# A two-layer kernel: retention's first six batches in one loop, and the row scatters of the second routed layer behind a wait

## The chip, the cores and the metric

The kernel runs on one core of a Trainium2 chip. The metric is the device time of one execution in microseconds. Five engines work beside each other, each through its own program: TensorE (PE, with its weight loads as PEld), VectorE (DVE), ScalarE (ACT), GpSimd (POOL), and SyncE (SP), which here only issues DMAs. They meet at semaphores, and nothing else orders them. Every wait and every increment is written by hand in the source; no scheduler moves anything.

## The reference

The input is x, 8 batches of 256 tokens of width 128 (2048 tokens in 16 tiles of 128). Two layers follow each other, each the sum of an attention-like part and a routed part over the same normalised input:

```python
xn = _layernorm(x)
x = x + _L0_attn_ref(xn, ...) + _L0_ffn_ref(xn, ...)   # state-space scan; 8 experts pick 512 tokens each
xn = _layernorm(x)
x = x + _L1_attn_ref(xn, ...) + _L1_ffn_ref(xn, ...)   # retention; each token picks 2 of 16 experts
```

The change lies in the second layer. Its retention and its routed part are:

```python
q, k, v = (einsum('bshd,hde->bshe', xh, W) for W in (Wq, Wk, Wv))      # 8 heads of width 16
scores = einsum('bnhd,bmhd->bhnm', q, k) * D[None]                      # D: causal decay gamma ** (n - m)
ret = einsum('bhnm,bmhd->bnhd', scores, v)
ret = (ret - mean) * rsqrt(var + EPS) * gn_w + gn_b                     # per head
out = (gated * sigmoid(gated) + ret) @ W2,   gated = x @ W1

topv, topi = top_k(softmax(x @ Wr + br), 2)                             # routed part
y_e = relu(x @ W1[e] + b1[e]) @ W2[e] + b2[e];   out = sum of topv * y_e over the two experts
```

## The kernel before, in words

**The second layer's stages.** After the first layer and a second normalisation, PE multiplies each token by the key, value and routing weights. DVE then works out the routing: for each token its two experts, and for each (token, choice) pair a row number in a DRAM table of 48 slots of 128 rows, sorted by expert. In the meantime PE does the gate and the retention states. Then three things run beside each other:

- *Retention*, batch by batch, on PE, DVE and ACT. For batch b: PE `project(b)` writes queries and keys to PSUM bank 4 (L1180, 4 matmuls); ACT `qk_out(b)` copies them out (L1564, L1566) and raises `qk_sb`; DVE `query_decay(b)` (L678) scales the queries, raises `qd_sb` and so frees bank 4; PE `scores(b)` (L1194, x32 in the trace) writes banks 0 to 3 and raises `s_ready` four times; DVE `decay(b, j)` (L685, four a batch) multiplies by the decay into `pm` (buffers `hbuf` and `zbuf` in turn) and raises `pm_ready`; ACT `values_out(b)` (L1574, L1575) brings the values; PE `retain(b)` (L1219, L1223) multiplies by the values and raises `r_ps`; ACT `ret_out(b)` (L1581) copies out and raises `r_free`. PE's order is scores of one batch, projection of the next, retain of the one before.
- *The scatters*, on POOL. For choice w = 0, then 1, POOL copies the weights (and for w = 1 the row numbers) into the rows (L1818, L1820) and issues 16 indirect DMAs, one a tile (L1822), which write 128 rows each to their slots in DRAM (`slots_in`). Each raises `scattered` by 16.
- *SP*, which waits for all 32 scatters (`scattered` at 33 x 16, with the zeroing before them) and for `qk_ps` at 8, then loads the first eight slot tiles into `xs` (L860) and issues three DMAs of the bias rows `b2p` (L868).

After the last batch PE, ACT and DVE normalise per head, multiply by the output weights and add the result to the sum (L725, four of them).

**The slot loop.** For slots 0 to 47: PE turns the rows (`turn_x`, L1321), multiplies by the slot's expert (`up`, L1330; bias L1342; `down`, L1344); DVE copies the expert's weights (L742, L743), does half of the relu (L751) and scales (L760); POOL scatters the result (L1830). PE's first `turn_x` waits for DVE's last attention sum, for the resident weights, for slot tile 0 and for all three rows of `b2p` (`ld_bp` at 48). Eight slots are unrolled, then a loop of eight slots a pass follows.

**Where the loops of retention stood.** On PE and DVE batches 0 and 1 are unrolled, batches 2 to 5 run in a loop of two batches a pass (two passes), and batches 6 and 7 are unrolled again. On ACT the loop of `qk_out(b)`, `ret_out(b - 2)`, `values_out(b)` runs over b = 2 to 7, three passes. A wait that has no meaning for the first two batches is left out in the unrolled part by `if later(b, 2)`. PE's `hidden_bias` (L1239) turns the hidden biases through bank 5 after `project(2)`; ACT copies them out (L1601, `b1t`) before it enters its loop.

Of the kernel before, what the change touches and what calls it, by code (L numbers as in the profile page):

```python
# [67 lines left out]
def layer_pair(nc, x, cf, mask_d, bits_i, bits_f, cols, conv_t, w_up1, w_up2, w_ll, a_log, a_log_t, w_down,  # L68
               wr0, w1_0, w2_0, b2_0, wq, wk, wv, wg, wo, wr1, br1, w1_1, w2_1, b_1, out):
    ctx = ExitStack()  # L70
    with ctx:
# [232 lines left out]
        def _(dve):  # L304
# [368 lines left out]
            def query_decay(b, par):  # L673

                dve.wait_ge(S["qk_sb"], b + 1)
                if later(b, 2):
                    dve.wait_ge(S["r_ps"], b - 1)
                V.tensor_tensor(qd[:, par, :], bank[4][:, P:L], qdec, ALU.mult).then_inc(S["qd_sb"], 1)  # L678

            def decay(b, par, j):  # L680

                dve.wait_ge(S["s_ready"], b * 4 + (j + 1))
                if later(b, 2):
                    dve.wait_ge(S["r_ps"], b - 1)
                V.tensor_tensor(pm[par][:, j, :, :, :], bank[j][:, :].rearrange("p (r c n) -> p r c n", r=2, c=2),  # L685
                                maskd[:, 2 * j:2 * j + 2, None, 0:P].broadcast_to([P, 2, 2, P]), ALU.mult).then_inc(S["pm_ready"], 1)
# [3 lines left out]
            query_decay(0, 0)  # L690
            for b in range(2):
                for j in range(4):
                    decay(b, b, j)
                    if b == 0 and j < 2:
                        states(j)
                query_decay(b + 1, 1 - b)
            with dve.Fori(0, NB // 2 - 2) as i:
                for par in range(2):
                    for j in range(4):
                        decay(i * 2 + (2 + par), par, j)  # L700
                    query_decay(i * 2 + (3 + par), 1 - par)
            for par in range(2):
# [68 lines left out]
        def _(sp):  # L771
# [93 lines left out]
            sp.wait_ge(S["b_split"], 1)  # L865
            sp.wait_ge(S["r_ps"], NB)
            for part, src in enumerate((bhi, bmid, blo)):
# [20 lines left out]
        def _(pe):  # L888
# [319 lines left out]
            def retain(b, par):  # L1208

                pe.wait_ge(S["pm_ready"], b * 4 + 4)  # L1210
                pe.wait_ge(S["qd_sb"], b + 1)
                pe.wait_ge(S["vs_sb"], b + 1)
                if later(b, 2):
                    pe.wait_ge(S["r_free"], b - 1)
                o = bank[6 + par]
                for c in range(2):
                    for r in range(2):
                        for j in range(4):
                            pe.matmul(o[32 * j:32 * j + 32, c * P:(c + 1) * P],  # L1219
                                      vmb[:, par, c, j, 2 * r:2 * r + 2, :].rearrange("p q d -> p (q d)"),  # L1220
                                      pm[par][:, j, r, c, :], start=(c == 0 and r == 0), stop=False, skip_group_check=True)
                for j in range(4):
                    m = pe.matmul(o[32 * j:32 * j + 32, P:L], smb[:, par, 32 * j:32 * j + 32], qd[:, par, :],  # L1223
                                  start=False, stop=True, skip_group_check=True)
                m.then_inc(S["r_ps"], 1)
# [16 lines left out]
            def centred(q):  # L1242

                pe.wait_ge(S["r_free"], 2 * q + 2)
                if q == 0:
# [15 lines left out]
            def spread(q):  # L1261

                pe.wait_ge(S["rstd_x"], q + 1)
                if q == 1:
                    pe.wait_ge(S["r_free"], NB)
                for r in range(4):
# [7 lines left out]
            scores(0, 0)  # L1274
            choices()
            project(1)
            scores(1, 1)
            retain(0, 0)
            project(2)
            hidden_bias()  # L1280
            with pe.Fori(0, NB // 2 - 2) as i:
                for par in range(2):
                    b = i * 2 + (2 + par)
                    scores(b, par)
                    project(i * 2 + (3 + par))
                    retain(i * 2 + (1 + par), 1 - par)
            scores(NB - 2, 0)
            project(NB - 1)
            retain(NB - 3, 1)
            scores(NB - 1, 1)  # L1290
# [60 lines left out]
        def _(act):  # L1351
# [217 lines left out]
            def values_out(b, par):  # L1569

                if later(b, 2):
                    act.wait_ge(S["r_ps"], b - 1)
                act.sem_inc(S["act_past"], 1)
# [4 lines left out]
            def ret_out(b, par):  # L1578
                act.wait_ge(S["r_ps"], b + 1)
                act.sem_inc(S["act_past"], 1)  # L1580
                nc.scalar.activation(retT[:, bass.ds(b * L, L)], bank[6 + par][:, 0:L], ACT.Copy).then_inc(S["r_free"], 1)  # L1581
# [27 lines left out]
            def square(q):  # L1609
                act.wait_ge(S["gc_ready"], q + 1)  # L1610
                act.wait_ge(S["r_ps"], NB - 1)
                nc.scalar.activation(hbuf[:, 1, q, :], bank[C_BANK[q]][:, :], ACT.Square).then_inc(S["gsq_ready"], 1)
# [47 lines left out]
        def _(pool):  # L1660
            link = Chain(pool, S["pool_link"])

            for name, n in (("psd_free", 4), ("ab_free", 8), ("p_ready", 2), ("y_free", 1), ("p_free", 8), ("dn_evac", 1), ("dn_ready", 2),
                            ):
# [149 lines left out]

            pool.wait_ge(S["scattered"], 16)
            for w in range(2):
                pool.wait_ge(S["scattered"], (1 + w * NT) * 16)
# [92 lines left out]
```

## Time and profile before

| | us |
|---|---|
| median of 3 runs (lowest, highest) | 717.78 (715.1, 720.55) |
| the profiled execution | 715.15 |
| its span | 713.2 |
| PE busy | 560.6 (79%) |
| DVE busy | 512.2 (72%) |
| ACT busy | 327.4 (46%) |
| POOL busy | 439.8 (62%) |

Busy time is summed over stages of very different kind, so the shares say little about the stretch in question, which is some 60 us long: retention from 531 to 572 us, per-head normalisation and output projection to 586 us, the slot loop from there to about 700 us. The page splits the span into 40 slices of 17.8 us. The chain of waits follows the work that ended last backwards; a "timeline" lists instructions in order of time, and gives behind each one in brackets how long its engine stood idle before it and what released it. The granted clock is the share of TensorE's full speed, 1.00 or 0.50.

### The profile page before, as it was taken

The numbers are of one execution on the slowest core, as the hardware profiler recorded it, in microseconds if no ns is written. First come the engines' busy times: TensorE is split into PE (matmuls) and PEld (weight loads), VectorE is DVE, ScalarE is ACT, GpSimd is POOL, SyncE is SP. The second block draws the span as 40 slices with busy tenths as digits, with TensorE's granted clock in tenths as the row PEclk, the third lists the DMA queues.
The fourth block names the chain that finished last, engine by engine and source line by source line (L and its number), as shares of the span: only waits on it lengthen the run. The fifth ranks groups of instructions, "written<-read, shape, count | busy, mean of one in ns | idle before, by whom it ended". The sixth has DMA issues, their size and how long they took to land.

```text
span 713.2 us, 12987 instructions
## 1 busy us (share of the span) xinstructions
PE 560.6 (79%) x3431; PEld 414.6 (58%) x3432; DVE 512.2 (72%) x1220; ACT 327.4 (46%) x792; POOL 439.8 (62%) x545
## 2 busy tenths in 40 slices
PE   3598956998999899899677797804638979999990
PEld 3433424766677576666564575703326669999990
DVE  7666499999899999999995622447465556655653
ACT  1733495766467566747322242301714534443330
POOL 3200077999999999989876877770127623444441
PEclk9999987999999999999896999955857989999996
DMA  7999000000000000003002345569301111211105
GB/s 230 184 300 284 5 0 0 2 1 0 2 1 0 0 0 0 0 0 118 0 9 94 89 138 158 155 200 355 143 5 54 47 50 37 57 52 55 46 23 177
DMA packets 59208, 54.80 MB, mean 77 GB/s; under 512 B 7775, under 2 KB 46198, under 8 KB 59040
## 3 DMA queue, kind: packets, MB, share of 16 engines
q1 hardware_dynamic: 53776, 42.56, 19.9%
q0 software_dynamic: 5392, 11.76, 6.2%
q8 instruction: 18, 0.29, 0.2%
q14 instruction: 22, 0.18, 0.1%
HBM read 34.22 MB, written 21.12 MB: 78 GB/s over the span
## 4 chain that ended last, share of the span: by engine, by line
PE 44%; DVE 23%; POOL 12%; ACT 8%; issue 8%; DMA 3%; DVEq 1%; SPq 1%; ACTq 0%; POOLq 0%
PE bank L1344 7%; DVE arena L512 7%; PE bank L1330 6%; PE bank L1043 5%; POOL expert_rows L1782 4%; PE bank L1045 4%; PE bank L1013 4%; POOL bd L1729 3%; DVE arena L475 2%; PE bank L948 2%; PE bank L983 2%; POOL arena L1741 2%; PE bank L1194 2%; DVE bn L314 1%; DMA xnw<-expert_rows 1%
## 5 line engine op out<-in xcount | busy, mean ns | idle before, releaser
L512 DVE TENSOR_TENSOR_SCAN arena<-bank,arena 128x256 f32<-128x256 f32 x256 | 160.8, 667 | 5.3 <-issue 5.3
L1484 ACT ACTIVATE arena<-delta,nega 128x256 f32<-128x256 f32 (+1 forms) x256 | 107.6, 499 | 7.6 <-DVE delta L464 5.7
L1741 POOL TENSOR_TENSOR arena<-arena 128x256 f32<-128x256 f32 x128 | 98.1, 771 | 19.2 <-DVE arena L475 14.1
L1043 PE MATMUL bank<-bd,xnw 128*128 128x258 f32 x256 | 84.6, 413 | 14.5 <-DVE arena L512 12.1
L1830 POOL DMA_INDIRECT pair_rows<-w1b,xnT x48 | 49.6, 1033 | 73.7 <-DVE w1b L760 65.2
L1013 PE MATMUL bank<-arena,ident 128*128 128x256 f32 x256 | 79.3, 394 | 9.1 <-POOL arena L1741 5.6
L475 DVE SCALAR_TENSOR_TENSOR arena<-arena,inva,bank 128x256 f32<-128x256 f32 x192 | 82.5, 456 | 0.0
L1720 POOL TENSOR_TENSOR bd<-cfs,btok 128x258 f32<-128x258 f32 x128 | 79.2, 639 | 0.0
L1045 PE MATMUL bank<-bd,xnw 128*128 128x256 f32 x256 | 78.0, 387 | 0.0
L1043 PEld LDWEIGHTS bank<-bd,xnw 128*128 128x128 f32 x256 | 44.5, 193 | 38.0 <-DVE arena L512 19.6
L1467 ACT ACTIVATE hbuf<-bank,inva 128x256 f32<-128x256 f32 x64 | 26.7, 469 | 75.7 <-PE bank L1031 75.6
L1344 PE MATMUL bank<-arena,hbuf 128*128 x384 | 55.6, 288 | 0.0
L1013 PEld LDWEIGHTS bank<-arena,ident 128*128 128x128 f32 x256 | 44.0, 195 | 17.7 <-POOL arena L1741 9.0
L1045 PEld LDWEIGHTS bank<-bd,xnw 128*128 128x128 f32 x256 | 49.8, 195 | 7.6
L1330 PE MATMUL bank<-xsT,xm 128*128 128x128 f32 x384 | 51.0, 276 | 0.6 <-DVE b1s L743 0.5
L1738 POOL TENSOR_TENSOR arena<-arena,hbuf 128x256 f32<-128x256 f32 x64 | 49.2, 769 | 0.9 <-DVE arena L475 0.8
L1344 PEld LDWEIGHTS bank<-arena,hbuf 128*128 128x128 f32 x384 | 46.5, 191 | 3.2
L1330 PEld LDWEIGHTS bank<-xsT,xm 128*128 128x128 f32 x384 | 46.6, 192 | 1.3 <-DVE b1s L743 1.1
L1782 POOL DMA_INDIRECT expert_rows<-gate,zbuf x32 | 39.2, 1225 | 10.5 <-issue 9.4
L742 DVE COPY xm<-bd 128x512 f32 x48 | 20.5, 428 | 31.4 <-issue 27.5
L1693 POOL COPY hbuf<-xm 128x512 f32<-128x512 f32 (+1 forms) x8 | 4.8, 610 | 59.0 <-ACT gate L1411 59.0
L1645 ACT ACTIVATE xsT<-bank 128x128 f32<-128x128 f32 x48 | 13.2, 277 | 58.0 <-PE bank L1321 58.0
(282 smaller groups left out, 1118.3 us busy)
## 6 DMA issues: line engine op xcount, KB each, us to landing
expert_rows<-bd SPq DMA_DIRECT2D x8, 1024.0 KB, 9.8
bd<-in_w SPq DMA_DIRECT2D x4, 1024.0 KB, 13.4
arena<-in_w SPq DMA_DIRECT2D x4, 1024.0 KB, 14.1
slots_in<-bd POOLq DMA_DIRECT2D x1, 3120.0 KB, 24.0
xnT<-slots_in SPq DMA_DIRECT2D x48, 65.0 KB, 1.8
bd<-in_w SPq DMA_DIRECT2D x8, 256.0 KB, 4.1
acc<-in_x SPq DMA_DIRECT2D x4, 256.0 KB, 3.3
arena<-in_cf SPq DMA_DIRECT2D x1, 1024.0 KB
```

Source lines behind the costliest of these rows:

```text
L475: m = V.scalar_tensor_tensor(out=zb[:, s % 8, r, :], in0=zb[:, s % 8, r, :], scalar=inva[:, h, n:n + 1], in1=c_bank(n2)[:, r * L:(r + 1) * ...
L512: m = V.tensor_tensor_scan(zb[:, s % 8, r, :], dw_bank(par, s)[:, r * L:(r + 1) * L], abar[:, s % 8, r, :], 0.0, ALU.add, ALU.mult)
L1013: pe.matmul(Y[:, h * L:(h + 1) * L], ident[:, :], zb[:, s % 8, 0, :], start=(s == 0), stop=(s == 15), skip_group_check=True).then_inc(S["p ...
L1043: pe.matmul(o[:, :, 0:P + 1], xT[:, par, 0, h * P:(h + 1) * P], bd[:, par, 0, 2 * n2:2 * n2 + 2, :], start=True, stop=False, skip_group_ch ...
L1045: pe.matmul(o[:, :, P:L], xT[:, par, 1, h * P:(h + 1) * P], bd[:, par, 1, 2 * n2:2 * n2 + 2, 0:P], start=False, stop=True, skip_group_chec ...
L1330: m = pe.matmul(bank[2 * (u % 2) + c // 2][:, c % 2 * P:(c % 2 + 1) * P], w1s[:, u % 2, c * P:(c + 1) * P], xsT[:, u % 2, :], start=True, ...
L1344: m = pe.matmul(bank[6 + u % 2][:, 0:P], hT[:, u % 2, c * P:(c + 1) * P], w2r[:, bass.ds(e, 1), c, :], start=False, stop=(c == HC - 1))
L1484: m = nc.scalar.activation(abar[:, s % 8, r, :], delta[:, h, bass.ds(b * L, L)], ACT.Exp, scale=negs[:, h, n:n + 1])
L1720: m = nc.gpsimd.tensor_tensor(bd[:, par, c, n, :], bid[:, None, :].broadcast_to([P, 2, P + 1]), btok[:, par, c, n, None].broadcast_to([P, ...
L1741: nc.gpsimd.tensor_tensor(zb[:, s % 8, 0, :], zb[:, s % 8, 0, :], zb[:, s % 8, 1, :], ALU.add).then_inc(S["q_ready"], 1)
L1782: nc.gpsimd.indirect_dma_start(out=moe[e], out_offset=bass.IndirectOffsetOnAxis(ap=idx[:, 4 * e + q:4 * e + q + 1], axis=0), in_=ye[:, e % ...
L1830: nc.gpsimd.indirect_dma_start(out=yd, out_offset=bass.IndirectOffsetOnAxis(ap=xs[:, u, P:P + 1].bitcast(I32), axis=0), in_=ys[:, u % 4, : ...
```

## The change

POOL's increments at the start now raise `r_ps` and `r_free` by two, and every threshold on them rises by two. So the waits of the first two batches hold trivially, and batches 0 and 1 can run through the same loop body as 2 to 5. PE's loop and DVE's loop then cover batches 0 to 5 in three passes. On DVE `query_decay(0)` and the two `states` come first, then the loop; on PE `hidden_bias` moves ahead of `project(1)`, and `project(2)` comes between `scores(1)` and `retain(0)`. POOL gets two more waits ahead of its first scatter: `qk_sb` at 3 and `pm_ready` at 8.

```diff
             def query_decay(b, par):
                 dve.wait_ge(S["qk_sb"], b + 1)
-                if later(b, 2):
-                    dve.wait_ge(S["r_ps"], b - 1)
+                dve.wait_ge(S["r_ps"], b + 1)
...
             query_decay(0, 0)
-            for b in range(2):
-                for j in range(4):
-                    decay(b, b, j)
-                    if b == 0 and j < 2:
-                        states(j)
-                query_decay(b + 1, 1 - b)
-            with dve.Fori(0, NB // 2 - 2) as i:
+            for j in range(2):
+                states(j)
+            with dve.Fori(0, NB // 2 - 1) as i:
                 for par in range(2):
                     for j in range(4):
-                        decay(i * 2 + (2 + par), par, j)
-                    query_decay(i * 2 + (3 + par), 1 - par)
+                        decay(i * 2 + par, par, j)
+                    query_decay(i * 2 + (1 + par), 1 - par)
...
             choices()
+            hidden_bias()
             project(1)
-            scores(1, 1)
-            retain(0, 0)
-            project(2)
-            hidden_bias()
-            with pe.Fori(0, NB // 2 - 2) as i:
+            with pe.Fori(0, NB // 2 - 1) as i:
                 for par in range(2):
-                    b = i * 2 + (2 + par)
-                    scores(b, par)
-                    project(i * 2 + (3 + par))
-                    retain(i * 2 + (1 + par), 1 - par)
-            scores(NB - 2, 0)
-            project(NB - 1)
-            retain(NB - 3, 1)
+                    scores(i * 2 + (1 + par), 1 - par)
+                    project(i * 2 + (2 + par))
+                    retain(i * 2 + par, par)
             scores(NB - 1, 1)
             retain(NB - 2, 0)
...
-            for name, n in (("psd_free", 4), ..., ("dn_ready", 2),
+            for name, n in (("psd_free", 4), ..., ("dn_ready", 2), ("r_ps", 2), ("r_free", 2),
...
             pool.wait_ge(S["scattered"], 16)
+            pool.wait_ge(S["qk_sb"], 3)
+            pool.wait_ge(S["pm_ready"], 8)
             for w in range(2):
                 pool.wait_ge(S["scattered"], (1 + w * NT) * 16)
                 link(nc.gpsimd.tensor_copy(xnw[:, :, P + 1], mx8[:, :, w]))
```

The first place is PE between the choice counts (L1169 before) and its retention loop. The names are PSUM bank and operands; `xnT,z2p` is a projection, `xm,w1b` the scores, `hbuf,xm` and `xm` the retain, `ident,w2b` the hidden bias. Before:

```order
L1180 MATMUL bank<-xnT,z2p 128x256 [waits qd_sb]
L1180 MATMUL bank<-xnT,z2p 128x256
L1194 MATMUL bank<-xm,w1b 128x128 [waits pm_ready,qk_sb]
L1194 MATMUL bank<-xm,w1b 128x128 x15
L1219 MATMUL bank<-hbuf,xm 32x128 [waits vs_sb,qd_sb,pm_ready]
L1219 MATMUL bank<-hbuf,xm 32x128 x15
L1223 MATMUL bank<-xm 32x128 x4
L1180 MATMUL bank<-xnT,z2p 128x256 [waits qd_sb]
L1180 MATMUL bank<-xnT,z2p 128x256
L1239 MATMUL bank<-ident,w2b 128x16 [waits ld_b,dve_done]
L1239 MATMUL bank<-ident,w2b 128x16 x3
L1281 UNCONDITIONAL_BRANCH
```

And with the change, where the same lines have other numbers (L1232 is the hidden bias, L1174 the projection, L1188 the scores, L1212 and L1216 the retain):

```order
L1232 MATMUL bank<-ident,w2b 128x16 [waits ld_b,dve_done]
L1232 MATMUL bank<-ident,w2b 128x16 x3
L1174 MATMUL bank<-xnT,z2p 128x256 [waits qd_sb]
L1174 MATMUL bank<-xnT,z2p 128x256
L1271 UNCONDITIONAL_BRANCH
L1271 ISA
L1181 ISA [waits qk_sb]
L1188 MATMUL bank<-xm,w1b 128x128 [waits pm_ready]
L1188 MATMUL bank<-xm,w1b 128x128 x15
L1174 ISA [waits qd_sb]
L1174 MATMUL bank<-xnT,z2p 128x256 x2
L1204 ISA
```

The hidden bias stands ahead of the projection of batch 1, the branch into the loop comes right behind that projection, and inside the loop the next projection follows the scores directly, with the retain after it.

The second place is POOL from the end of the bias split (`ccur`) to the end of the scatters. Before:

```order
L1812 CAST ccur<-delta 16x128 [waits pool_link]
L1818 COPY xnw<-mx 128x16 [waits pool_link,scattered]
L1822 DMA slots_in<-xnw,slot 6144x130 [waits pool_link]
L1822 DMA slots_in<-xnw,slot 6144x130 x15
L1818 COPY xnw<-mx 128x16 [waits scattered]
L1820 COPY xnw<-tok 128x16 [waits pool_link]
```

With the change:

```order
L1798 CAST ccur<-delta 16x128 [waits pool_link]
L1806 COPY xnw<-mx 128x16 [waits pool_link,pm_ready,scattered,qk_sb]
L1810 DMA slots_in<-xnw,slot 6144x130 [waits pool_link]
L1810 DMA slots_in<-xnw,slot 6144x130 x15
L1806 COPY xnw<-mx 128x16 [waits scattered]
L1808 COPY xnw<-tok 128x16 [waits pool_link]
```

Nothing moves here; the first copy alone carries the two new waits.

## Rows read from the trace of the kernel before

**Rows 1.** Chain that ended last: start us, us, what ran.

```profile
535.50 2.09 PE bank L1194 x32
...
541.05 0.36 PE bank L1239 x4
...
543.01 1.72 PE bank L1194 x32
...
548.19 1.21 PE bank L1194 x32
...
551.91 1.29 PE bank L1194 x32
```

**Rows 2.** Waits of SP: instruction, releaser, us, times, longest.

```profile
SPq L860 <- DMA slots_in<-xnw,slot: 14.6, 1, 14.6
```

**Rows 3.** Timeline, 574 to 590: start, us, engine, instruction [idle before <-releaser].

```profile
574.16 0.96 POOL L1822 DMA_INDIRECT slots_in<-xnw,slot  x1 [0.30 <-issue]
...
576.45 3.69 SPq L860 DMA_DIRECT2D xnT<-slots_in  x8
...
581.56 0.93 SPq L868 DMA_DIRECT2D zbuf<-ccur  x1
...
584.40 2.02 DVE L725 TENSOR_TENSOR acc<-acc,bank 128x512 f32<-128x512 f32 x3
...
586.47 0.44 PE L1321 MATMUL bank<-ident,xnT 128*128 128x128 f32 x2 [0.78 <-DVE acc L725]
...
587.44 1.16 PE L1330 MATMUL bank<-xsT,xm 128*128 128x128 f32 x8 [0.53 <-DVE b1s L743]
```

**Rows 4.** DMA issues from 576 to 584: count, KB each, us to landing.

```profile
zbuf<-ccur SPq DMA_DIRECT2D x1, 4.0 KB, 2.1
```

**Rows 5.** Timeline of POOL, start of the scatters.

```profile
532.19 0.21 POOL L1818 COPY xnw<-mx 128x16 f32<-128x16 f32 x1 [0.23 <-POOL ccur L1812]
532.89 1.04 POOL L1822 DMA_INDIRECT slots_in<-xnw,slot  x1 [0.49 <-POOL xnw L1818]
```

**Rows 6.** Groups by line, busy us and mean ns, then idle: POOL from 532 to 576.

```profile
L1822 POOL DMA_INDIRECT slots_in<-xnw,slot x32 | 30.9, 965 | 9.9 <-issue 9.1 <-POOL xnw L1818 0.5 <-POOL xnw L1820 0.3
```

**Rows 7.** Timeline, 529 to 552, of PE, DVE and ACT.

```profile
531.92 2.05 PE L1180 MATMUL bank<-xnT,z2p 128*128 128x256 f32 x4 [10.75 <-DVE xm L678]
...
534.08 1.27 DVE L685 TENSOR_TENSOR hbuf<-bank,delta 128x512 f32<-128x512 f32 x2
534.09 0.38 ACT L1564 ACTIVATE w1b<-bank 128x256 f32<-128x256 f32 x1 [14.26 <-PE bank L1180]
...
537.59 2.48 DVE L685 TENSOR_TENSOR zbuf<-bank,delta 128x512 f32<-128x512 f32 x4 [2.03 <-PE bank L1194]
...
541.77 0.38 ACT L1564 ACTIVATE w1b<-bank 128x256 f32<-128x256 f32 x1
...
542.05 0.83 ACT L1566 ACTIVATE xm<-bank,parity 128x256 f32<-128x256 f32 x2
...
549.29 1.13 PE L1180 MATMUL bank<-xnT,z2p 128*128 x4
```

**Rows 8.** PE by half microseconds: us, busy (x), granted clock, DMA share, GB/s.

```profile
540.00:540.50 0.50, 0.50 (x3) 0.94 0.00 0
...
543.50:544.00 0.50, 0.50 (x19) 0.50 0.14 42
...
576.00:576.50 0.50, 0.04 (x1) 0.50 0.00 0
...
581.00:581.50 0.50, 0.50 (x6) 0.98 0.40 111
```

**Rows 9.** Timeline of PE, 599 to 612, from unrolled slots into the loop.

```profile
600.93 1.16 PE L1344 MATMUL bank<-arena,hbuf 128*128 x8
601.92 0.27 PE L1321 MATMUL bank<-ident,xnT 128*128 128x128 f32 x1
```

**Rows 10.** The page, part 5, same columns: the slot loop's scatters.

```profile
L1830 POOL DMA_INDIRECT pair_rows<-w1b,xnT x48 | 49.6, 1033 | 73.7 <-DVE w1b L760 65.2
```

More of the change, by code:

```diff
@@ L682, in decay @@
                 dve.wait_ge(S["s_ready"], b * 4 + (j + 1))
-                if later(b, 2):
-                    dve.wait_ge(S["r_ps"], b - 1)
+                dve.wait_ge(S["r_ps"], b + 1)
                 V.tensor_tensor(pm[par][:, j, :, :, :], bank[j][:, :].rearrange("p (r c n) -> p r c n", r=2, c=2),
@@ L865, in _ @@
             sp.wait_ge(S["b_split"], 1)
-            sp.wait_ge(S["r_ps"], NB)
+            sp.wait_ge(S["r_ps"], NB + 2)
             for part, src in enumerate((bhi, bmid, blo)):
@@ L1212, in retain @@
                 pe.wait_ge(S["vs_sb"], b + 1)
-                if later(b, 2):
-                    pe.wait_ge(S["r_free"], b - 1)
+                pe.wait_ge(S["r_free"], b + 1)
                 o = bank[6 + par]
@@ L1242, in centred @@
             def centred(q):
-                pe.wait_ge(S["r_free"], 2 * q + 2)
+                pe.wait_ge(S["r_free"], 2 * q + 4)
                 if q == 0:
@@ L1264, in spread @@
                 if q == 1:
-                    pe.wait_ge(S["r_free"], NB)
+                    pe.wait_ge(S["r_free"], NB + 2)
                 for r in range(4):
@@ L1571, in values_out @@
                 if later(b, 2):
-                    act.wait_ge(S["r_ps"], b - 1)
+                    act.wait_ge(S["r_ps"], b + 1)
                 act.sem_inc(S["act_past"], 1)
@@ L1578, in ret_out @@
             def ret_out(b, par):
-                act.wait_ge(S["r_ps"], b + 1)
+                act.wait_ge(S["r_ps"], b + 3)
                 act.sem_inc(S["act_past"], 1)
@@ L1610, in square @@
                 act.wait_ge(S["gc_ready"], q + 1)
-                act.wait_ge(S["r_ps"], NB - 1)
+                act.wait_ge(S["r_ps"], NB + 1)
                 nc.scalar.activation(hbuf[:, 1, q, :], bank[C_BANK[q]][:, :], ACT.Square).then_inc(S["gsq_ready"], 1)
@@ L1661, in _ @@
             link = Chain(pool, S["pool_link"])
-            for name, n in (("psd_free", 4), ("ab_free", 8), ("p_ready", 2), ("y_free", 1), ("p_free", 8), ("dn_evac", 1), ("dn_ready", 2),
+            for name, n in (("psd_free", 4), ("ab_free", 8), ("p_ready", 2), ("y_free", 1), ("p_free", 8), ("dn_evac", 1), ("dn_ready", 2), ("r_ps", 2), ("r_free", 2),
                             ):
```

## The prediction

> **What bounds the kernel now.** I read the page first, then the chain of waits around the stage that the change touches, then SP's waits, then the timelines.
>
> The page gives a span of 713.2 us, and its list of costliest groups does not even hold the row scatters (L1822) that the change delays. So they look free, and the question is how free. In the chain [rows 1] the stretch from 531.5 to 543 us is retention: DVE's decays, then PE's `scores(1)` (L1194), `retain(0)` (L1219, L1223), `project(2)` (L1180), `hidden_bias` (L1239), then ACT's copies for batch 2 and PE's `scores(2)` at 543.01. No scatter is on it. Further on the chain goes through the attention sums, and the slot loop of the second routed layer is PE back to back.
>
> The scatters have another reader, SP. It waits 14.6 us for them [rows 2], and only then loads the first eight slot tiles and, behind these in its own queue, three small rows of bias (`b2p`, L868). PE's first transpose of the slot loop (L1321) waits for all of that as well as for DVE's last attention sum. The end of that race is in [rows 3]: the last scatter is issued from 574.16 to 575.12, SP's loads start at 576.45 and take 3.69 us, the third bias row is issued at 581.56 and lands 2.1 us later [rows 4], so at 583.66. DVE's last sum ends at 584.40 + 2.02 = 586.42, and PE begins at 586.47. Today attention is last, and the scatter chain has 586.42 - 583.66 = **2.76 us of slack**. This is the number that the change must not exceed.
>
> **The scatter train.** It starts at 532.89 [rows 5] and its last issue ends at 575.12 [rows 3]: 42.23 us for 32 scatters, of which 32 x 0.965 = 30.9 us are busy and 9.1 are thirty pauses of 0.30 that wait for nothing seen [rows 6]; the rest is the turn between the halves. The last one, with DVE idle beside it, takes 0.96 after a pause of 0.30 [rows 3], the same as the mean, so the pitch of 1.27 us is POOL's own. The train keeps its length wherever it starts.
>
> **The change, part by part.**
>
> 1. *The gate on POOL.* It reaches the first copy (L1818) at 532.19 [rows 5]. Now it must also wait for `qk_sb` 3 (ACT's copies of batch 2's queries and keys) and `pm_ready` 8 (all decays of batches 0 and 1). When do they come? I replay the new order with durations of the trace. The decays of batch 0 end at 534.08 + 1.27 = 535.35 [rows 7], with or without the states between them, since DVE does the same six operations. `hidden_bias` now stands ahead of `project(1)`, in time that PE spent idle: 0.36 us at the high clock [rows 1], so at most 0.7 at the low one, starting near 531.4. `project(1)` then slips from 531.92 by about 0.3, to end near 534.3; ACT's copies end near 535.5, as the decays do. So `scores(1)` starts at 535.5 as before and ends at 537.6 [rows 1]. Next is `project(2)`, ahead of `retain(0)` now: at the low clock it takes the 2.05 us of its twin at 531.92 [rows 7], to 539.7. ACT's copies start 0.12 later (534.09 against 533.97) and take 1.11 (541.77 to 542.88) [rows 7]: `qk_sb` 3 at 540.95. `pm_ready` 8 comes at 537.59 + 2.48 = 540.07 [rows 7]. The gate opens at 540.95, and with the 0.7 us from copy to first scatter [rows 5] plus a hop of 0.1 to 0.15 the first scatter starts at 541.8. **Delay: 541.8 - 532.9 = 8.9 us.** Ends: 8.2 if PE's clock rises earlier, 10.8 if the queries come as late as before (542.88).
>
> 2. *What is behind POOL's wait.* All 32 scatters, then SP's wait, its eight loads, three bias rows, and PE's first transpose. Nothing else of POOL's is due. Shifted whole: the third bias row lands at 583.66 + 8.9 = 592.56 and PE starts at 592.65 instead of 586.47: **+6.2 us**.
>
> 3. *PE comes cold to the slot loop.* Today the gap in front of it is short and the clock stays at 1.00. With the change PE finishes attention near 583 and then has nothing for nine to ten microseconds. In the trace a pause of 1.6 us was enough once: `hidden_bias` ended at 541.41, `scores(2)` began at 543.01 [rows 1], and from 543.5 the granted clock was 0.50 [rows 8]. After a restart the clock was 0.50 for 4.5 us of work twice: from 535.50 [rows 1] to 540.0, and from just before 576.5 to 581.0 [rows 8]. At 0.50 four projections took 2.05 us, at 1.00 they took 1.13 [rows 7], 1.81 times. The slot loop is PE back to back [rows 9], 48 slots long, so 4.5 us at the low clock are worth 4.5/1.81 = 2.5 us of work: **+2.0 us**. Against this, 0.97 us pass today from the first transpose to the first L1330 at 587.44 [rows 3], part of it waiting for DVE to fetch slot 0's weights; with DVE long done that is near 0.7: **-0.3 us**.
>
> 4. *The merged loop.* Batches 0 and 1 go through the loop on PE and DVE, three passes in place of two. Taking `hidden_bias` and ACT's `b1t` copy out of the way and `project(2)` ahead of `retain(0)` lets `scores(2)` start at 541.1, not 543.01, without the pause after which the clock fell. `scores(3)`, 3.7 us on (548.19 to 551.91 is one batch [rows 1]), comes at 544.8, not 548.19: attention ends 3.4 us earlier. It **costs and gives nothing**: its cover is the scatter chain, which then ends 592.6 - 583.0 = 9.6 us after it. Were that cover gone, it would be the whole effect, -3.4.
>
> 5. *Loop entries.* One on PE and one on DVE move forward, and there is one more taken branch on each. PE goes from the unrolled slots into the slot loop between the L1344 group at 600.93 and the L1321 at 601.92 and shows no idle time [rows 9]. From 0 up to the 1.2 us that PE stands idle at the new place anyway (534.3 to 535.5); I take 0. The Trainium skill (Runtime: NRT & Kernel Launch, Instruction fetch mechanics) says that a taken branch to code outside the fetched window stalls until a transfer brings it. By that rule the gate opens later by whatever such a stall exceeds PE's idle 1.2 us, which is a part of rival B; the entry just named shows no stall.
>
> 6. *POOL's scatters beside DVE.* They now run on to about 584, beside the attention sums and the first two weight copies (L742). A scatter beside those copies takes 1.033 us on average (L1830) [rows 10] against 0.965 for L1822 [rows 6]: under 0.1 us each, for one or two. The Trainium skill (SBUF: State Buffer, SBUF: two separate sides) says that a DVE copy from SBUF to SBUF keeps GpSimd from writing descriptors while it runs; by that the sum would be larger by the length of each copy that falls on the last scatters. The rows just named show less.
>
> The pre-set counts of `r_ps` and `r_free` shift every threshold by two and cost POOL two increments at the start: 0.
>
> **Sum:** 6.2 + 2.0 - 0.3 = **+7.9 us** on the profiled execution's 715.15 us: 723.05. That execution is at the low end of the three timed runs (715.1, 717.78, 720.55); the mean of the four is 717.15. I put the sum on that: **725.0 us**.
>
> **Rivals.**
>
> *A. No cold start.* As forecast, but the clock rises at once or the fill of the first slots hides it. For: the first slots wait for ACT and DVE too. Against: 4.5 us at 0.50 after both long pauses. +5.9 to 6.2: 723.2 us.
>
> *B. A later gate.* PE or ACT loses time at the new loop entry, or `qk_sb` 3 comes at 542.88 as now. For: PE's clock is low there, and both waits are at the end of a chain of four engines' work. Against: the slot loop's entry [rows 9]. Up to 1.9 us more for the gate: +9.8, 727.0 us.
>
> *C. Faster: the scatter train shortens and attention sets the start.* If the pitch is not POOL's own but comes from sharing with the crowded stretch 532 to 541, it could shrink later. For attention to be last, the last scatter would have to end by 583.0 - 8.54 (575.12 to 583.66) = 574.5, 32.7 us after 541.8: 1.0 us each against 1.27. It breaks even with today at 577.9, 1.1 us each. Then the gain is item 4's: -3.4, 713.8 us. Against: the same 0.96 and 0.30 us in the quiet end of the train [rows 3].
>
> *D. The gate does nothing.* POOL is there at 532.2 and `pm_ready` 8 can't come before PE's `scores(1)`, which is at 535.5. Excluded.
>
> **Chances and range.** Forecast 0.52, A 0.22, B 0.20, C 0.03, the rest (a part of the delay absorbed somewhere, +3 to +5) 0.03. Spread of the runs: 0.4% either way. Low end: A, on a sum basis of 715.1, is 721.0, and I go to 720.5; high end: B on a basis of 719.5 is 729.3; I take **720.5 to 729.5**. A change under 1% (7.2 us) can hardly be told from none here. Slower by over 1% (above 724.96): six tenths of the forecast, nearly all of B, a little of A: 0.54. Faster by over 1% would need more than C gives, with luck of the runs: 0.02. Within 1%: 0.44.
>
> **What the changed profile would show.** Right: the first L1822 scatter near 541.8 and the last ending near 584; SP's loads at 585.4; PE's first L1321 at 592.6, released by a DMA and not by DVE's sum; PE idle for nine microseconds ahead of it and the clock at 0.50 for some 4.5 us after; `scores(2)` near 541.1; the last attention sum near 583.0. Each is a step that can be wrong alone: a first scatter at 543 or later is B; a clock of 1.00 at 594 is A; a train well under 42 us is C. If the first L1321 starts by 587, the slack of 2.76 us was misread, and the whole forecast with it.

## The result and the profile after

| | before | changed |
|---|---|---|
| median, 10 runs each | 715.45 us | 723.87 us |
| lowest, highest | 712.9, 720.55 | 721.13, 725.8 |
| ratio | | 1.0107, 95% interval 1.0081 to 1.0134 |
| profiled execution: span | 713.2 | 721.5 |

The changed kernel is slower by 1.07% (0.81 to 1.34%), 7.7 us on 715.45. With more runs the median of before came down from 717.78 to 715.45.

The two spans differ by 8.3 us, but not all of that is the change. The spans of the kernels below vary already ahead of it: DVE's last routing step, `eidx` (L654), starts at 531.15 before and at 532.35 after, between 528.2 and 534.3 in all traces. So times are given from here on as distances from the start of that instruction, written with a plus.

The timeline of the changed kernel, from the gate to the first scatters (columns as in [rows 3]; L1806 is the first copy, L1810 the scatter, L1552 ACT's copies of the queries, L1188 `scores`):

```profile
532.35 0.19 DVE L654 TENSOR_SCALAR eidx<-ekf 128x48 int32<-128x48 f32 x1
...
538.79 2.48 DVE L683 TENSOR_TENSOR zbuf<-bank,delta 128x512 f32<-128x512 f32 x4 [1.97 <-PE bank L1188]
...
541.27 0.83 ACT L1552 ACTIVATE xm<-bank,parity 128x256 f32<-128x256 f32 x2
...
542.23 0.21 POOL L1806 COPY xnw<-mx 128x16 f32<-128x16 f32 x1 [9.07 <-ACT xm L1552]
...
542.84 1.17 PE L1188 MATMUL bank<-xm,w1b 32*128 32x128 f32 x32
542.93 1.04 POOL L1810 DMA_INDIRECT slots_in<-xnw,slot  x1 [0.49 <-POOL xnw L1806]
```

POOL's first copy, at 532.19 before [rows 5], now stands idle for 9.07 us and is released by ACT's copies of batch 2's queries, which end at 541.27 + 0.83 = 542.10. The decays (538.79 + 2.48 = 541.27) were there before them. The first scatter starts at +10.58; before it was +1.74. The gate has delayed it by 8.84 us.

The same view where the train ends and the slot loop begins (L712 and L719 are DVE's attention sums, L854 SP's slot tiles, L862 the bias rows, L1307 the first transposes, L1330 `down`):

```profile
577.83 1.11 POOL L1810 DMA_INDIRECT slots_in<-xnw,slot  x1 [0.30 <-issue]
...
578.75 0.75 DVE L712 SCALAR_TENSOR_TENSOR xm<-xm,colv,delta 128x512 f32<-128x512 f32 x1
...
579.25 1.08 POOL L1810 DMA_INDIRECT slots_in<-xnw,slot  x1 [0.31 <-issue]
...
582.78 2.02 DVE L719 TENSOR_TENSOR acc<-acc,bank 128x512 f32<-128x512 f32 x3
...
584.55 0.95 POOL L1810 DMA_INDIRECT slots_in<-xnw,slot  x1 [0.30 <-issue]
...
586.83 3.68 SPq L854 DMA_DIRECT2D xnT<-slots_in  x8
...
591.93 0.59 SPq L862 DMA_DIRECT2D zbuf<-ccur  x1
...
593.93 0.66 PE L1307 MATMUL bank<-ident,xnT 128*128 128x128 f32 x2 [9.85 <-DMA zbuf<-ccur]
...
594.83 2.05 PE L1316 MATMUL bank<-xsT,xm 128*128 128x128 f32 x8 [0.24 <-ACT xsT L1631]
...
598.19 1.16 PE L1330 MATMUL bank<-arena,hbuf 128*128 x8
```

Against [rows 3] three things have changed places. DVE's last sum ends at 584.80 (+52.45), 2.8 us earlier than before (+55.27), and nobody waits for it. PE's first transpose (+61.58 against +55.32) is released by a DMA, the third bias row, after 9.85 us without a matmul. And the first products take 2.05 us a group of eight, where it was 1.16. The granted clock in half microseconds, the third number (columns as in [rows 8]), says why:

```profile
584.00:584.50 0.50, 0.08 (x1) 1.00 0.00 0
...
586.50:587.00 0.50, 0.00 (x0) 0.98 0.00 0
587.00:587.50 0.50, 0.00 (x0) 0.50 0.00 0
...
593.50:594.00 0.50, 0.07 (x1) 0.50 0.00 0
...
596.50:597.00 0.50, 0.50 (x4) 0.50 0.00 0
597.00:597.50 0.50, 0.50 (x6) 0.78 0.00 0
```

It stayed at 1.00 for 2.9 us of idleness (PE's last product ends at 584.08), was 0.50 from 587.0, and stayed there for the first 3.3 us of the slot loop. From the first transpose to the first `down` of slot 0 PE now takes 598.19 - 593.93 = 4.26 us; before it was 3.22. So in the traces the change is 6.26 us of later start and 1.04 us of slower start, 7.30 together, and 7.10 at the end of the span.

### The profile page after: what moved, and what is told of

It is laid out like the page before. It is cut to its first block, busy times and chain, and to the rows that moved or that the text cites. A ratio compares the mean times of both kernels' runs of the same rounds, so it can differ in the third digit from the quotient of the medians.

```text
span 721.5 us, 13018 instructions
## 1 busy us (share of the span) xinstructions
PE 566.4 (79%) x3431; PEld 416.9 (58%) x3432; DVE 512.0 (71%) x1220; ACT 327.4 (45%) x792; POOL 442.5 (61%) x545
## 4 chain that ended last, share of the span: by engine, by line
PE 40%; DVE 21%; POOL 17%; issue 9%; ACT 7%; DMA 3%; SPq 1%; DVEq 1%; ACTq 0%; POOLq 0%
PE bank L1330 7%; DVE arena L512 7%; PE bank L1316 6%; POOL expert_rows L1768 5%; PE bank L1037 5%; POOL slots_in L1810 4%; PE bank L1039 4%; PE bank L1007 4%; POOL bd L1715 3%; PE bank L942 2%; DVE arena L475 2%; PE bank L977 2%; POOL arena L1727 2%; DVE bn L314 1%; PE bank L1025 1%
## 5 line engine op out<-in xcount | busy, mean ns | idle before, releaser
L1037 PE MATMUL bank<-bd,xnw 128*128 128x258 f32 x256 | 84.2, 411 | 14.5 <-DVE arena L512 12.1
L1330 PE MATMUL bank<-arena,hbuf 128*128 x384 | 55.6, 288 | 0.0
L1330 PEld LDWEIGHTS bank<-arena,hbuf 128*128 128x128 f32 x384 | 46.5, 191 | 3.2
L736 DVE COPY xm<-bd 128x512 f32 x48 | 20.6, 428 | 31.5 <-issue 27.3
```

The source lines that it names most:

```text
L1037: pe.matmul(o[:, :, 0:P + 1], xT[:, par, 0, h * P:(h + 1) * P], bd[:, par, 0, 2 * n2:2 * n2 + 2, :], start=True, stop=False, skip_group_ch ...
L1330: m = pe.matmul(bank[6 + u % 2][:, 0:P], hT[:, u % 2, c * P:(c + 1) * P], w2r[:, bass.ds(e, 1), c, :], start=False, stop=(c == HC - 1))
```

## The experiments

Eleven kernels were run. The table puts their traces side by side, in us from the start of `eidx`: the first scatter; the end of DVE's last attention sum; PE's first transpose of the slot loop, and what released it (A: DVE's sum, B: the third bias row, T: slot tile 0); the start of the first `down`. The last column is the measured ratio times the median of before in the same session. Each session had its own runs of before, with medians of 715.5 to 716.2.

| kernel | scatter | attention | transpose | down | us against before |
|---|---|---|---|---|---|
| before | 1.74 | 55.27 | 55.32 A | 58.54 | |
| changed | 10.58 | 52.45 | 61.58 B | 65.84 | +7.7 (5.8 to 9.6) |
| e1, gate only | 12.85 | 55.53 | 63.63 B | 68.18 | +9.2 (6.6 to 11.9) |
| e2, loop only | 1.74 | 52.56 | 52.62 A | 55.84 | -3.0 (-4.5 to -1.5) |
| e5, gate a batch earlier | 5.21 | 52.35 | 56.47 B | 61.43 | +1.9 (0.6 to 3.2) |
| e6, gate a batch later | 14.79 | 52.09 | 65.81 B | 70.83 | +12.1 (10.3 to 14.0) |
| e3, bias rows awaited late | 10.59 | 52.11 | 56.12 T | 62.08 | +4.8 (2.9 to 6.7) |
| e7, 28 idle transposes | 10.59 | 52.03 | 60.98 B | 66.02 | +6.9 (5.5 to 8.4) |
| e11, 70 idle transposes | 10.58 | 52.31 | 61.26 B | 64.27 | +5.4 (3.4 to 7.4) |
| e8, order only | 1.74 | 52.17 | 53.45 B | 57.89 | -0.4 (-1.9 to 1.2) |
| e9, order, bias rows late | 1.74 | 52.05 | 52.10 A | 56.95 | -2.8 (-4.1 to -1.4) |
| e10, loop, code shifted | 1.74 | 51.91 | 53.12 B | 57.56 | -0.6 (-2.1 to 0.9) |
| e4, loop, bias rows late | 1.75 | 52.08 | 52.14 A | 55.45 | -2.9 (-4.5 to -1.3) |

### Is it the gate, and does its delay count one to one?

**e1, the gate without the loop.** The kernel before, with

```diff
             pool.wait_ge(S["scattered"], 16)
+            pool.wait_ge(S["qk_sb"], 3)
+            pool.wait_ge(S["pm_ready"], 8)
```

> The kernel before with the two new waits of POOL alone; nothing of retention is merged or reordered. Theory (the gate shifts the scatter train whole, and with it the start of the slot loop): in the kernel before the queries of batch 2 are out at 542.88, so the first scatter starts 0.9 us later, near 543.8, 10.9 us later than before; less the slack of 2.76 us the first transpose of the slot loop comes 8.1 us later, and the low clock at its start costs 1.0 more: +9.1 us against the kernel before (+8.0 to +10). Rival (the merged loop is what costs): 0. Third theory (gate and merged loop share the cost about equally): +4.

Measured +9.2. The gate alone is dearer than the whole change, because in the old order the queries of batch 2 are out later: the train starts at +12.85. The rival that the merged loop costs has fallen.

**e2, the loop without the gate.** The changed kernel, with

```diff
             pool.wait_ge(S["scattered"], 16)
-            pool.wait_ge(S["qk_sb"], 3)
-            pool.wait_ge(S["pm_ready"], 8)
```

> The changed kernel without the two new waits of POOL; the merged loop and the new order on PE stay. Theory: attention ends some 3 us earlier, the scatter chain stays where it was and has 2.76 us of slack, so the slot loop starts 2.7 us earlier, with the clock at 1.00: -2.7 us against the kernel before (-2 to -3.2). Rival (scatters in flight while the engines branch into the loop hold up their code, which the gate was to avoid): scores(2) later than in the kernel before, 0 to +3 us. Second rival (the gain on paper is given back by the low clock): -0.5 to +0.5.

Measured -3.0, the first version that beats both kernels. The timeline of its start of the slot loop:

```profile
571.18 0.96 POOL L1808 DMA_INDIRECT slots_in<-xnw,slot  x1 [0.30 <-issue]
...
573.48 3.68 SPq L854 DMA_DIRECT2D xnT<-slots_in  x8
...
578.57 0.59 SPq L862 DMA_DIRECT2D zbuf<-ccur  x1
578.77 2.02 DVE L719 TENSOR_TENSOR acc<-acc,bank 128x512 f32<-128x512 f32 x3
...
580.85 0.44 PE L1307 MATMUL bank<-ident,xnT 128*128 128x128 f32 x2 [0.78 <-DVE acc L719]
```

The third bias row, issued at 578.57, lands 1.7 us later, at 580.3, half a microsecond ahead of DVE's last sum (580.79), so attention sets the start again. The rival that scatters in flight hold up the engines' way into the loop is not borne out either: `scores(2)` starts at +10.58 with the scatters running and at +10.49 in the changed kernel, where they wait.

**e5 and e6, the gate moved by a batch each way.** In the changed kernel the two thresholds (3 and 8) were set to 2 and 4 in e5, and to 4 and 12 in e6.

> The changed kernel with the gate one batch earlier: POOL waits for the queries of batch 1 (2 instead of 3) and the decays of batch 0 (4 instead of 8). Theory (a delay counts one to one beyond the slack of 2.76 us): the decays of batch 0 end at 535.35 in the trace of the kernel before, so the first scatter starts near 536.2, 3.3 us later than before; the slot loop starts 0.5 us later, and PE's pause ahead of it is 3 to 4 us, which may or may not drop the clock: +0.5 to +1.5 us. Rival (a cost that comes with the gate as such, whatever its place): +7 to +8. Rival (no slack, the delay counts from its first microsecond): +3.3 to +4.3.

> The changed kernel with the gate one batch later: the queries of batch 3 (4 instead of 3) and the decays of batch 2 (12 instead of 8). Theory (beyond the slack every microsecond of delay counts): in the changed kernel's trace the decays of batch 2 end at 544.12 + 2.48 = 546.60 and the queries of batch 3 are out at 546.39, against 542.10 for the gate as it is, so the train starts 4.5 us later and everything behind it too: +4.5 against the changed kernel, +12.2 us against the kernel before (+11 to +13.5). Rival (POOL's train catches up where less runs beside it): +8 to +10.

Measured +1.9 and +12.1. The delay of the first scatter against before is 3.47, 8.84, 11.11 and 13.05 us in e5, the changed kernel, e1 and e6; the first transpose is later by 1.15, 6.26, 8.31 and 10.49. The difference of each pair is 2.3 to 2.8: a slack of that size, and beyond it one to one. e5 came out above its own forecast of +0.5 to +1.5, though its interval reaches into it. Its start is late by 1.15 instead of 0.5 (two scatters were slow, 1.24 and 1.08 us, see step 6 below, and SP began 1.50 us behind the last one instead of 1.33), and its low clock lasted to 591.6, so that `down` comes 4.96 us behind the first transpose.

### What does PE wait for?

**e3, the bias rows awaited where they are used.** The changed kernel, with

```diff
-            pe.wait_ge(S["ld_bp"], 3 * 16)
...
                 pe.wait_ge(S["hT_hi"], k + 1)
+                if not later(k, 1):
+                    pe.wait_ge(S["ld_bp"], 3 * 16)
```

> The changed kernel, in which PE waits for the three bias rows right before the first product that uses them (the slot's second matrix) and not before the first transpose. Theory (what ends PE's idle time is the last bias row, five microseconds behind the first slot tile in SP's queue): the first transpose of the slot loop starts at about 588.9, not 593.9, the first products of slots 0 and 1 run before the bias rows land, and the first product with bias starts near 593.9 instead of 598.0: 3.5 to 4.2 us less than the changed kernel, +3.5 to +4.2 us against the kernel before. Rival (PE waits for the slot tiles themselves, not for the bias): no change against the changed kernel, +7.7.

Measured +4.8, 2.9 us less than the changed kernel; the intervals of the two overlap, so the weight lies on the traces. The first transpose is released by a slot tile, 5.5 us earlier, and the first `down` comes 3.8 us earlier, at +62.08, when the third bias row has landed (issued at +59.79, 1.7 us to land). PE stands idle for 1.01 us ahead of its first product with bias; the profile puts this down to DVE's relu (L745) of slot 1, but `down` of slot 0 waits only for slot 0's relu, which ended at 592.73, and for the bias rows, of which the third landed at 594.54. So the rows of 4 KB each that stand last in SP's queue were the end of the chain. The forecast of +3.5 to +4.2 was a little low, inside the interval of 2.9 to 6.7; in this trace a code packet (see e8 below) falls at 591.4, beside the bias rows, and stretches the issue of the second from 0.59 to 1.10 us.

**e4, the same on the loop-only kernel.**

> The loop-only kernel (no gate) in which PE also waits for the bias rows only before the first product with bias. Theory: without the gate DVE's last attention sum releases the slot loop, and the bias rows land some 0.4 us ahead of it, so nothing is gained by waiting for them later: 0 to -0.3 us against the loop-only kernel, -3 us against the kernel before. Rival (the bias rows were the last releaser there too): -4 us or less.

Measured -2.9 beside -3.0 for the loop alone: as the theory has it, nothing. The margin was thinner than the 0.5 us of e2, though: in e4's trace attention ends earlier, at +52.08, and the third bias row lands at +52.11, level with it.

### What does the cold start cost?

**e7 and e11, PE kept busy.** The changed kernel, with 28 (e7) or 70 (e11) transposes of the identity into a free bank:

```diff
             pe.wait_ge(S["dve_done"], 16)
             pe.wait_ge(S["ld_w1"], 8 * 16)
+            for _ in range(28):
+                pe.transpose(bank[7][:, 0:P], ident[:, :], ident[:, :])
```

> The changed kernel with 28 needless transposes of the identity on PE, after DVE's last attention sum and ahead of the slot loop, some 7.5 us of work into a bank that is free there; the results stay the same. Theory (PE starts the slot loop at the low clock because it has stood idle): the clock is 1.00 when the slot loop begins, the first transpose comes at the same time behind the bias rows, and the time from it to the first down product falls from 4.26 to about 3.2 us: 1.0 us less than the changed kernel, +6.7 us against the kernel before. Rival (the first slots are slow for another reason, such as ACT and DVE in turn): clock 1.00 but still 4.2 us, +7.7.

e7 did not test what it was made for. The 28 transposes took 3.28 us, not 7.5, PE stood idle for 5.6 us behind them, and the clock fell just as the slot loop began, at 593.0, and rose again at 599.8: 5.04 us to the first `down`, measured +6.9.

> The changed kernel with 70 needless transposes on PE ahead of the slot loop. In the run with 28 they took 3.28 us, 0.117 each, not the 7.5 expected, so PE stood idle for 5.6 us again and the clock fell to 0.50 as the slot loop began. 70 take 8.2 us and end at about 592.7 of that trace, 0.7 us ahead of the first transpose. Theory (idle time is what makes the start slow): clock 1.00 from the first slot on, 3.2 us from the first transpose to the first down product where the changed kernel took 4.26: +6.6 us against the kernel before. Rival (the first slots wait for something else): +7.7.

The timeline of PE in e11, and its clock ahead of and in the slot loop:

```profile
582.47 7.86 PE L1299 MATMUL bank<-ident 128*128 128x128 f32 x70 [0.78 <-DVE acc L719]
591.36 0.44 PE L1309 MATMUL bank<-ident,xnT 128*128 128x128 f32 x2 [1.03 <-DMA zbuf<-ccur]
592.15 1.13 PE L1318 MATMUL bank<-xsT,xm 128*128 128x128 f32 x8 [0.35 <-ACT xsT L1633]
...
594.37 1.16 PE L1332 MATMUL bank<-arena,hbuf 128*128 x8
```

```profile
590.50:591.00 0.50, 0.00 (x0) 1.00 0.05 8
...
591.50:592.00 0.50, 0.30 (x2) 1.00 0.00 0
...
594.00:594.50 0.50, 0.50 (x5) 1.00 0.00 0
```

The clock is 1.00 throughout, and `down` comes 3.01 us behind the first transpose instead of 4.26. Measured +5.4 against +7.7 for the changed kernel; the intervals overlap (3.4 to 7.4, 5.8 to 9.6), so the times agree with the 1.25 us of the trace and do not fix the gain. What it does show is that the slow start is the clock's.

### Does the earlier attention come from the loop or from the order?

**e8, the order alone.** The kernel before, unrolled, with

```diff
+            hidden_bias()
             project(1)
             scores(1, 1)
-            retain(0, 0)
             project(2)
-            hidden_bias()
+            retain(0, 0)
```

> The kernel before, unrolled as it was, with PE's order alone changed: hidden_bias ahead of project(1), project(2) ahead of retain(0); no gate, no merged loop. Theory (the earlier attention comes from the order, not from the loop): as in the run with the loop alone, scores(2) starts about 10.5 us after DVE's last routing step instead of 11.9, without the drop of the clock behind it, and the slot loop 2.7 us earlier: -2.5 to -3.2 us. Rival (the merged loop itself is what helps, fewer instructions ahead of it): 0 to -0.5.

Measured -0.4, no change: by its time the rival has won, by its trace it has not. `scores(2)` starts at +10.12 and the last sum ends at +52.17, as early as in any kernel with the loop. But PE's first transpose is released by the bias row, 1.3 us later, at the low clock. SP's timeline in e8, and the instruction queue's line in the quarter microsecond from 578.25:

```profile
576.61 4.55 SPq L860 DMA_DIRECT2D xnT<-slots_in  x8
...
582.58 0.59 SPq L868 DMA_DIRECT2D zbuf<-ccur  x1
```

```profile
q8 instruction: 1, 0.02, 23.0%
```

SP's eight loads take 4.55 us, against 3.68 in e2 and in the changed kernel. In their midst lies one packet of code of 16 KB (the page counts 18 packets with 0.29 MB); that it is PE's is what e10 below tests. In e2 that packet comes in the quarter microsecond from 582.5, in the changed kernel in that from 598.5, both behind the bias rows. In the kernel before it comes in that from 581.0 and hits the bias rows themselves: the last issue takes 0.93 us [rows 3] instead of 0.59, and the rows land after 2.1 to 2.5 us instead of 1.8. The merged loop makes PE's program shorter (the page of the changed kernel counts 17 packets), and so would move the block boundary to another place in it.

Two runs test this.

**e9: the order alone, with the bias rows awaited late**, as in e3.

> The order-only kernel (unrolled, no gate), in which PE waits for the bias rows only before the first product with bias. In the order-only run attention ended 3.1 us earlier, but the last bias row, not attention, released the slot loop: SP's eight loads took 4.55 us there and 3.68 in the loop-only run. Theory (the order gives the same 3 us as the loop, and only the late bias rows took it back): attention sets the start again, -2.5 to -3.2 us against the kernel before. Rival (unrolled code is slower by itself): 0 to -0.5, as in the order-only run.

**e10: the loop alone, with PE's later code pushed back by 80 records**:

```diff
             down0(E0 - 1)
+            for _ in range(20):
+                pe.transpose(bank[6][:, 0:P], ident[:, :], ident[:, :])
```

> The loop-only kernel with 20 needless transposes (80 matmul and weight-load records) on PE between the two layers, where it stands idle for over 20 us; they only push the later code of PE 80 instructions further. In the order-only run one 16 KB packet of the instruction queue fell at 578.3, among SP's eight loads; in the loop-only run it fell at 582.5, behind them, some 80 records of PE later. Theory (the place of the code packet is what decides whether the bias rows are late): the packet moves to 575 to 577, SP's loads take about 4.5 us, the bias rows land behind attention and the clock drops: the gain of 3.0 us shrinks to 0 to -1.2. Rival (the packet is chance and harms nothing, the merged loop helps by itself): -3.0 as without the shift.

e9 measured -2.8: with the wait moved, unrolled code is as fast as the loop, though its packet lay among SP's loads too (4.74 us). In e10 the packet moved to 580.5 and SP's loads, which began at 577.98, took 4.32:

```profile
577.98 4.32 SPq L854 DMA_DIRECT2D xnT<-slots_in  x8
...
583.71 0.59 SPq L862 DMA_DIRECT2D zbuf<-ccur  x1
```

```profile
585.71 0.42 PE L1309 MATMUL bank<-ident,xnT 128*128 128x128 f32 x2 [1.93 <-DMA zbuf<-ccur]
...
586.47 2.05 PE L1318 MATMUL bank<-xsT,xm 128*128 128x128 f32 x8 [0.35 <-DVE b1s L737]
```

The bias row is the last releaser again, PE idles for 1.93 us, the clock is at 0.50 for the first group, and the time is -0.6, its interval just overlapping that of e2 (-4.5 to -1.5); in the traces `down` comes 1.7 us later than in e2. Nothing else differs from e2 but twenty transposes in a place where PE has 25 us to spare. The packet is not the whole of these 1.7 us: it stretched the loads by 0.64, while attention ended earlier in this trace than in e2 (+51.91 against +52.56), so that the row would have been the last by some 0.3 us without it (an estimate: it was issued at 583.71 and took 1.75 us to land, which is +52.87; less 0.64 that is +52.23), and 1.22 us of the 1.7 are the low clock (4.44 from the first transpose to `down` against 3.22). What ties the packet to the loads is all thirteen traces together: they take 4.32, 4.55 and 4.74 us in the three in which a packet falls among them, and 3.68 or 3.69 in the ten others. (The forecast place of the packet, 575 to 577, was stated for e2's trace, which runs 4.4 us ahead of this one.)

e2, e4 and e9 (-3.0, -2.9, -2.8) can't be told apart. e4 has the merged loop and does not wait for the bias rows at its start; in e9, which does not either, a packet among the loads took nothing from the time. So e4 should hang less on where a code packet falls than e2, but no run moved the packet in e4.

## Why the forecast came out, and where its steps missed

- **The slack of 2.76 us.** Right as read, and the dose series gives 2.3 to 2.8. But it was not as fixed as the prediction made it: it contained a code packet that stretched SP's bias rows. Without it (591.93 + 1.8, less the end of the train at 585.50: 8.23 us instead of 8.54) the slack would have been 3.1, an estimate.
- **The scatter train keeps its length.** Nearly: 42.57 us instead of 42.23. These 0.34 us and the 0.31 that the missing packet gave back cancelled, which was luck.
- **Step 1, the gate.** Forecast 8.9 us, measured 8.84. The releaser was the one named. `hidden_bias` ran at 530.33, 2 us ahead of `eidx` and not at 531.4, so `project(1)` slipped by under 0.1 us instead of 0.3; `scores(1)` waited for the decays and started at +4.34 against +4.35 before, so this changed nothing.
- **Step 2, +6.2 us for the start of the slot loop.** Measured 6.26, by a DMA, as forecast.
- **Step 3, the cold start.** The mechanism was right, the size was not: 2.0 - 0.3 = 1.7 forecast, 1.04 in this trace. The term of 2.0 us is the one that was too large: against e11, which ran the same start at 1.00 in 3.01 us, the low clock cost 4.26 - 3.01 = 1.25 us, since it lasted for 3.3 us of the slot loop and not 4.5. The 0.3 for weights already fetched was near: 3.01 in e11 against 3.22 before. Over the eight traces whose first products ran at the low clock behind an unbroken wait for the bias rows or attention (the changed kernel, e1, e5 to e10) `down` follows the first transpose after 4.26 to 5.04 us, 4.7 in the mean, which is 1.0 to 1.8 more than the 3.22 of before. How long the clock stays low varied between executions and no row told it beforehand. Rival A (no cold start at all) is refuted by the clock.
- **Step 4, the merged loop.** It gives nothing under the gate, right. Its size was too large: attention ended 2.8 us earlier, not 3.4. `retain(0)` was counted at the high clock and took its 2.2 us at the low one (`scores(2)` +10.49 instead of about +10). The pause after which the clock fell is gone, as forecast: `scores(2)` took 1.17 us instead of 1.72 [rows 1]. The prediction filed the gain under the loop, though it named the order as its cause; e9, unrolled and as fast, shows that it is the order.
- **Step 5, loop entries.** No cost, right: `scores(1)`, the first work behind PE's new entry, starts as early as before (step 1). The rule of the Trainium skill cited there (Runtime: NRT & Kernel Launch, Instruction fetch mechanics) has another half that mattered: code comes in blocks of 16 KB over the sequencer's own DMA queue, and that is mostly hidden. For PE it was hidden here, as no wait of PE stands at the packets in question. For SP, which had transfers under way, one block cost 0.9 us in e8 (4.55 against 3.68). By what way the packet slows SP's issue no run shows.
- **Step 6, scatters beside DVE.** Off in place and size. Of the weight copies (L736) the first, at 585.28, met only the last 0.22 us of the last scatter, which took 0.95. Three scatters beside the attention sums took 1.11, 1.08 and 1.08 us instead of 0.96, 0.39 in all. Beside them DVE runs L712 (L718 in the unrolled kernels), which reads two operands in SBUF. Two more lines of the same timeline, for the contrast:

```profile
582.02 0.96 POOL L1810 DMA_INDIRECT slots_in<-xnw,slot  x1 [0.30 <-issue]
...
582.12 0.75 DVE L712 SCALAR_TENSOR_TENSOR xm<-xm,colv,delta 128x512 f32<-128x512 f32 x1
```

  This scatter began before its L712 and was not delayed. The one at 579.25 began while an L712 ran (578.75 to 579.50), and ended 0.83 us after it. It is the same in all thirteen traces: apart from the first of each train, eight scatters took over 1.00 us (three here, two in e5, one in e6, two in e11, 1.03 to 1.27 us); each began while an L712 had run for 0.3 to 0.6 us and had 0.20 to 0.44 us left, and each ended 0.83 us after the end of that L712. Where the L712 beside a scatter started with it or after it, or had 0.10 us or less left, and none was in its middle at the scatter's start, the scatter took 0.95 or 0.96 us; e1, e3 and e7 have only such cases (trains of 42.16 to 42.27 us). DVE's L711, L719 and the decays, with one operand in PSUM, ran across the start of scatters and left them under 1.00 us. The Trainium skill (SBUF: State Buffer, SBUF: two separate sides) says that a DVE instruction with two SBUF inputs and a GpSimd operation that reads SBUF share ports, and that whichever starts first has them for its whole length. For a scatter that comes second these traces agree (1.03 to 1.27 us instead of 0.96). L712 itself took its 0.75 us (0.76 once) beside a scatter that had begun first, so they show no wait the other way. The prediction had looked at the copies alone and trusted the small difference of two means. The lines are read from traces made for other questions; no run varied this alone.
- **Rival B, a later gate**, is not what happened; e1, whose gate opened 2.3 us later, shows what it would have cost: +9.2. **Rival C**, a shorter train, is refuted by every trace: 42.16 to 42.66 us. What C would have given, attention in front, is e2, -3.0.
- **The level.** The forecast of 725.0 put 7.9 us on 717.15, a mean of four executions; ten gave a median of 715.45. So the base was 1.7 us too high. The two medians are 8.4 us apart, 0.5 more than the forecast (the measured ratio makes it 7.7, with 5.8 to 9.6 as its interval), and the two misses partly cancel in the 1.1 us between 725.0 and 723.87. The sum fits better than its terms: the trace has 6.26 + 1.04 = 7.30 us.

## To carry to other kernels

A chain that never shows among the critical waits can still have only a few microseconds of slack: take its end and the end of the work that hides it from the same timeline before delaying it, and count beyond the slack one to one. A wait belongs before the instruction that uses the data, not before the stage: three bias rows of 4 KB at the end of a queue held up a stage that did not need them yet. And when an edit gives back what its trace seems to gain, look at the tail of the DMA queues, the code packets among them.

## What the hardware showed that was not expected

- A code packet of 16 KB on the instruction queue, which moved when PE's code alone was shifted, stretched SP's issue of eight loads of 65 KB from 3.68 to 4.32, 4.55 and 4.74 us in three kernels, and where it hit the small rows made them land in 2.1 to 2.5 us instead of 1.8. Where it falls depends on the length of the program ahead of it: 80 more records of PE moved it, and `down` came 1.7 us later in the trace, part of it for other reasons (see e10), and the measured time was 2.4 us longer (-0.6 against -3.0, the intervals just overlapping).
- The granted clock fell after very different pauses: 2.9 us after the last matmul in the changed kernel, 5.2 us in e7, and in e9, where PE had rested only 0.8 and 0.5 us, at 587.6 in the middle of its first products; e4, with much the same pauses, kept 1.00. From the first transpose of the slot loop it took 3.3 us to rise in the changed kernel and 6.4 in e7. The cold start itself is certain, its length is not.
- A row scatter issued by GpSimd while DVE was in the middle of an instruction with two operands in SBUF took up to 1.27 us instead of 0.96, and ended 0.83 us after that instruction in all eight cases of the thirteen traces.
